# Two-layer transformer block: in every attention turn VectorE, not GpSimd, adds up the second parts of query blocks 6 and 7

## The chip, the cores and the metric

The kernel runs on one core of a Trainium2 chip. A core has five engines that work in parallel, each through its own instruction queue in order: TensorE (matrix products; PE in the profile, its weight loads PEld), VectorE (DVE), ScalarE (ACT), GpSimd (POOL) and SyncE (SP, which issues transfers here). They tell each other of finished work through semaphores. The metric is the device time of one execution in microseconds.

## The reference

The reference computes two transformer layers on 4 sequences of 1024 tokens with 128 features. The change touches only the attention of the first layer: 16 heads of width 64, four of them sharing one key and value head, rotary position encoding on queries and keys, a causal mask, and a softmax over the keys.

```python
q = _apply_rope(q, cos, sin)
k = _apply_rope(k, cos, sin)
qg = q.reshape(b, HKV, G, s, D)
scores = jnp.einsum('bkgqd,bkpd->bkgqp', qg, k) * scale
scores = jnp.where(causal, scores, jnp.float32(-1e+30))
probs = jax.nn.softmax(scores, axis=-1)
out = jnp.einsum('bkgqp,bkpd->bkgqd', probs, v).reshape(b, H, s, D)
```

After the attention come a mixture of 8 experts with two choices per token, and in the second layer a selective scan and a second mixture of experts with a capacity per expert. Between them stand layer norms with a shift, scale and gate from a conditioning vector.

## The kernel before

**Turns.** The attention goes through 16 turns, one for each sequence and key head (`GROUPS`; turn g). A turn treats 8 query blocks of 128 tokens for the 4 heads that share the key head. It has two passes. The first pass (steps `s1`) multiplies queries and keys on TensorE, and VectorE takes the row maximum of each result (line 879: one custom instruction and a short read-out of its accumulator). The second pass (steps `s2`) computes the scores again, transposed, for one block of keys and one of queries with all four heads: two matmuls of 512 columns (lines 749 and 750) that also take the maximum off. ScalarE writes their exponentials into one of 9 buffers `prob` (line 983, step `exp2`). GpSimd masks the diagonal blocks (line 1020). TensorE multiplies `prob` with the values (line 766, steps `pv`).

**Sums.** The softmax needs the sum over the keys. The blocks of one query block form runs: `RUNS` has ten, numbered 0 to 9; query blocks 0 to 5 are one run each, query blocks 6 and 7 are two each, split into the keys 0 to 3 (runs 6 and 8) and the rest (runs 7 and 9). The `prob` buffers of a run are added up into one of two buffers `acc`: the first two by line 1030, each further one by line 1033. TensorE then multiplies `acc` by ones (line 778, steps `sum`), which sums over the 128 partitions. At a pair of query blocks ScalarE takes the inverse and VectorE scales the output (line 909, steps `take`).

**Who adds.** `by_vector(g, n)` says whether VectorE adds run n of turn g (line 897) or GpSimd does (lines 1030 and 1033). In the kernel before it is VectorE in the last turn for the odd runs, and GpSimd in all other cases.

**Rotary work.** For a later turn the queries and keys are projected (line 715) and rotated: VectorE shuffles neighbours into the buffer `other` (line 851) and multiplies the projection by the cosine (852); GpSimd multiplies `other` by the sine (1004); VectorE adds the two (856, step `join_rot`); ScalarE copies the sum (962 or 965), and VectorE takes the rest that the copy lost (866 or 869, step `split`).

**Order.** `attention_plan()` gives each step a place on a common axis of turns and sorts; every engine walks this one list and does its own part, so each queue has a fixed order. The second pass of turn g stands beside the first pass of turn g + 1 and the rotary work of turn g + 2. An `exp2` step stands 0.012 of a turn behind its `s2` step (`LAG_EXP2`), on ScalarE, GpSimd and VectorE alike.

**Banks.** TensorE writes all scores and projections into a ring of 6 PSUM banks. A table made ahead from the plan gives every step the bank that will have been free longest, and TensorE waits for the engine that reads the bank's former content: VectorE for row maxima and rotary sums, ScalarE for exponentials. In the names of the trace, `first_h` is the layer's input, `ring` these banks, `x` and `k` the rotated queries and keys, `neg_m` the row maxima and `mask` the mask that goes into them.

Of the kernel before, what the change touches and what calls it, by code (L numbers as in the profile page):

```python
# [356 lines left out]
GROUPS = BATCH * HKV  # L357
# [19 lines left out]
def runs():  # L377

    out = []
    for batch in BATCHES:  # L380
        for qb in dict.fromkeys(qb for qb, _ in batch):
            out.append([unit for unit in batch if unit[0] == qb])
    return out


RUNS = runs()
# [75 lines left out]
def attention(nc, sems, a, h_t, attn_t, wo, ident, eps, zeros, stats, mv, mod_t, gates, slots_in, sorted_in, by_token, slots_zero):  # L462
# [3 lines left out]
    with ExitStack() as ctx:  # L466
# [76 lines left out]

        def by_vector(g, n):

            return g == GROUPS - 1 and n % 2 == 1

        bank, before, had, held = {}, {}, [None] * NBANK, [-1.0] * NBANK
        had[0:TPB // 4] = [("turn", 0, n) for n in range(TPB // 4)]
        for at, step in timed:  # L550
            kind, key = step[0], step[1:]
            if kind in HOLD:
                n = 2 if kind == "s1" and key[2] * P >= BANK else 1
# [17 lines left out]
            elif kind == "split":  # L571
                g, r = key
# [11 lines left out]
            elif kind == "rows":  # L584
                g, c = key
                rows_pe.add(key), shift_act.add(key)
                for _ in range(G):
                    rows_in[g % 2][c].add(key)
            elif kind == "s2":
                s2_pe.add(key)  # L590
            elif kind == "exp2":
                g, unit = key[0], key[1:]
                s2_exp.add(key)
                if unit[0] == unit[1]:
                    causal.add(key)
                if unit != RUNS[RUN_OF[unit]][0]:
                    if by_vector(g, RUN_OF[unit]):
                        turned.add(key)
                    else:
                        summed.add(key)  # L600
            elif kind == "pv":
                pv_pe.add(key)
            elif kind == "sum":
                sum_pe.add(key)
            elif kind == "norm":
                log_l.add(key), inv_act.add(key)
            elif kind == "take":
                o_norm.add(key)
            elif kind == "out":
                wo_pe.add(key), wo_scale.add(key), added.add(key)  # L610
            elif kind == "again":
                x_again.add(key[0])
# [31 lines left out]
        def added_up(g, unit):  # L644

            if by_vector(g, RUN_OF[unit]):
                return turned.sem, turned.at[(g,) + unit]
            return summed.sem, summed.at[(g,) + unit]
# [344 lines left out]
        def gpsimd(e):  # L993
            e.memset(zeros[:, :, :], 0.0).then_inc(by_pool, 1)
            e.wait_ge(by_pool, 1)
            for step in plan:
# [15 lines left out]
                elif kind == "exp2":  # L1012
                    g, unit = key[0], key[1:]
                    i, n = unit_order[key], RUN_OF[unit]
                    run = RUNS[n]
                    tile = prob[i % NPROB]
                    e.wait_ge(s2_exp.sem, s2_exp.at[key])
                    if unit[0] == unit[1]:

                        e.affine_select(tile[:, :], tile[:, :], [[0, G], [1, P]], ALU.is_ge, 0.0, base=0,  # L1020
                                        channel_multiplier=-1).then_inc(causal.sem, 1)
                        e.wait_ge(causal.sem, causal.at[key])
                    if unit == run[0] or by_vector(g, n):
                        continue
                    m = sum_order[g, n]
                    total = acc[m % NACC]
                    if unit == run[1]:
                        acc_free(e, m)
                        first = prob[unit_order[(g,) + run[0]] % NPROB]
                        e.tensor_tensor(total[:, :], first[:, :], tile[:, :], ALU.add).then_inc(summed.sem, 1)  # L1030
                    else:
                        e.wait_ge(summed.sem, summed.at[key] - 1)
                        e.tensor_tensor(total[:, :], total[:, :], tile[:, :], ALU.add).then_inc(summed.sem, 1)  # L1033
                elif kind == "add":
                    b, n = key
                    tile = b * TPB + n
                    e.wait_ge(wo_scale.sem, wo_scale.at[key])
                    if n == 0:
                        e.wait_ge(x_again.sem, x_again.at[b])
                    e.tensor_tensor(x[:, tile, :], x[:, tile, :], scaled[:, n % 2, :], ALU.add).then_inc(added.sem, 1)  # L1040
# [2477 lines left out]
```

## Time and profile before

| | us |
|---|---|
| median of 3 runs (1734.8 to 1736.2) | 1735.3 |
| the profiled execution | 1734.2 |
| its span, from the first to the last instruction | 1732.5 |
| TensorE busy | 1479.0 (85%) |
| VectorE busy | 1234.9 (71%) |
| GpSimd busy | 1156.9 (67%) |
| ScalarE busy | 796.2 (46%) |

An engine is busy while it works on data, not while it waits or issues transfers. The attention covers about three fifths of the span; the rest are the experts, the scan and the second experts, in which other engines are the busiest. Busy shares over the whole span mix these stages. In the rows of a timeline the first number is the start in us from the begin of the span, the second the duration, then come engine, line, operation, output and inputs; in brackets stands the idle time of the engine just before and what ended it. Starts of neighbouring instructions can overlap by some 0.1 us, since an engine begins the next one while the last one drains.

### The profile page before, as it was taken

To read this page: it belongs to the slowest core of one execution; us is meant where nothing else is said; L and a number is where in the kernel's file an instruction comes from. 1 tells how busy PE (TensorE), PEld (TensorE's weight loads), DVE (VectorE), ACT (ScalarE), POOL (GpSimd) and SP (SyncE) were. 2 spreads that over 40 slices of the span, in tenths; PEclk is the share of its full clock that TensorE was granted. 3 is DMA by queue.
4 is the path that set the end of the run, shared out by engine and by line. 5 is a ranking of instruction groups with operands and counts; after the bars stand their busy time and mean duration, and the time that the engine had idled before them with its cause. 6 is when DMAs were issued, how large, how long until landed. Compare 5 with 4: busy or idle time off the path is not lost. (4 is left out here: it accounts for less than half of the span.)

```text
span 1732.5 us, 26909 instructions
## 1 busy us (share of the span) xinstructions
PE 1479.0 (85%) x8683; PEld 986.3 (57%) x8683; DVE 1234.9 (71%) x2834; ACT 796.2 (46%) x1384; POOL 1156.9 (67%) x1023
## 2 busy tenths in 40 slices
PE   4799899999999999999999999989976646544994
PEld 3355556666555655555755657888853313313994
DVE  6976766666776666776677644666469998996774
ACT  2146444335445345544344443535466766532441
POOL 3277677677777577777577754465667565877774
PEclk7599999999999999999999999999978878675997
DMA  6253343323331311312212203024466454533336
GB/s 176 60 109 75 77 96 74 86 59 92 83 86 39 84 37 38 74 44 64 53 38 58 55 13 91 7 65 114 113 171 158 124 140 126 135 113 115 91 94 176
DMA packets 129234, 151.72 MB, mean 88 GB/s; under 512 B 15828, under 2 KB 88928, under 8 KB 128713
## 3 DMA queue, kind: packets, MB, share of 16 engines
q1 hardware_dynamic: 121928, 135.40, 32.4%
q0 software_dynamic: 7168, 14.62, 2.7%
q8 instruction: 71, 1.16, 0.3%
q14 instruction: 67, 0.54, 0.1%
HBM read 65.56 MB, written 34.21 MB: 58 GB/s over the span
## 5 line engine op out<-in xcount | busy, mean ns | idle before, releaser
L879 DVE CUSTOM_DVE_ANT_0 ring<-ring,mask 128x128 f32<-128x128 f32 (+7 forms) x512 | 384.5, 769 | 196.9 <-PE ring L733 131.0
L983 ACT ACTIVATE prob<-ring 128x512 f32<-128x512 f32 x576 | 317.2, 598 | 300.6 <-PE ring L750 299.2
L1033 POOL TENSOR_TENSOR acc<-acc,prob 128x512 f32<-128x512 f32 x263 | 336.4, 1279 | 88.3 <-ACT prob L983 67.2
L766 PE MATMUL ps_o<-prob,v 128*64 128x256 f32 x2304 | 281.6, 386 | 0.8 <-issue 0.7
L749 PE MATMUL ring<-x,k 128*128 128x512 f32 x576 | 263.9, 458 | 5.4 <-ACT prob L983 5.4
L750 PE MATMUL ring<-x,k 128*128 128x512 f32 x576 | 227.1, 394 | 0.0
L766 PEld LDWEIGHTS ps_o<-prob,v 128*64 128x64 f32 x2304 | 154.3, 137 | 97.6 <-issue 30.8
L1030 POOL TENSOR_TENSOR acc<-prob 128x512 f32<-128x512 f32 x139 | 178.0, 1281 | 44.9 <-ACT prob L983 43.4
L3073 POOL TENSOR_TENSOR hc<-st,m_crep 128x1024 f32<-128x1024 f32 x64 | 149.7, 2341 | 77.9 <-DVE st L2759 67.7
L1004 POOL TENSOR_TENSOR other<-other,sin 128x512 f32<-128x512 f32 x96 | 122.3, 1274 | 88.7 <-DVE ring L852 88.6
L749 PEld LDWEIGHTS ring<-x,k 128*128 128x128 f32 x576 | 107.9, 187 | 90.1 <-issue 57.0
L1020 POOL TENSOR_SCALAR_AFFINE_SELECT prob<-prob 128x512 f32<-128x512 f32 x128 | 81.7, 638 | 77.2 <-ACT prob L983 77.2
L732 PE MATMUL ring<-k,x 64*128 64x320 f32 (+3 forms) x256 | 108.4, 448 | 25.4 <-ACT prob L983 13.4
L732 PEld LDWEIGHTS ring<-k,x 64*128 64x128 f32 x256 | 46.2, 190 | 132.1 <-issue 56.8
L750 PEld LDWEIGHTS ring<-x,k 128*128 128x128 f32 x576 | 108.7, 189 | 19.5 <-issue 7.0
L733 PE MATMUL ring<-k,x 64*128 64x320 f32 (+3 forms) x256 | 110.0, 455 | 0.0
L735 PE MATMUL ring<-k,x 128*128 128x128 f32 (+3 forms) x256 | 81.1, 360 | 23.6 <-DMA x<-other 9.8
L778 PE MATMUL ps_l<-acc,v_one 128*64 128x256 f32 x576 | 87.5, 381 | 1.2 <-POOL acc L1033 1.1
L2745 DVE TENSOR_TENSOR m_ps_bu<-x_rep,m_ps_b 128x512 f32<-128x512 f32 x128 | 82.8, 679 | 3.0 <-ACT m_ps_b L3029 2.7
L987 ACT ACTIVATE ps_l<-ps_l 128x512 f32<-128x512 f32 x64 | 37.2, 582 | 97.1 <-PE ps_l L778 97.1
L1317 POOL DMA_INDIRECT slots_in<-attn_t,f_slot x64 | 67.6, 1057 | 21.2 <-issue 16.4
L2759 DVE TENSOR_TENSOR_SCAN st<-da,st,m_ps_bu 128x512 f32<-128x512 f32 x64 | 81.4, 1272 | 0.1
(427 smaller groups left out, 3051.5 us busy)
## 6 DMA issues: line engine op xcount, KB each, us to landing
x<-other SPq DMA_DIRECT2D x256, 128.0 KB, 2.3
x_rep<-u_mem SPq DMA_DIRECT2D x64, 512.0 KB, 4.6
x<-rot SPq DMA_DIRECT2D x128, 128.0 KB, 2.3
sorted_in<-zeros SPq DMA_DIRECT2D x3, 1548.0 KB, 10.4
e_sorted<-sorted_in SPq DMA_DIRECT2D x18, 258.0 KB, 3.2
sorted_out<-e_hid SPq DMA_DIRECT2D x18, 256.0 KB, 2.4
slots_in<-zeros SPq DMA_DIRECT2D x2, 2192.0 KB, 13.6
c_rows<-slots_in SPq DMA_DIRECT2D x16, 274.0 KB, 3.0
```

Of the source, the lines that this page charges most:

```text
L732: e.matmul(ps[:, 0, :], x1[g % 2][0:D, h, qs], k1[g % 3][0:D, 0:n // 2], start=True, stop=True)
L733: mm = e.matmul(ps[:, 1, :], x2[g % 2][D:P, h, qs], k1[g % 3][D:P, n // 2:n], start=True, stop=True)
L749: e.matmul(banks(step, BANK), k1[g % 3][:, ks], x1[g % 2][:, :, qs], start=True, stop=False)
L750: e.matmul(banks(step, BANK), k2[g % 3][:, ks], x2[g % 2][:, :, qs], start=False, stop=True).then_inc(s2_pe.sem, 1)
L766: mm = e.matmul(ps_o[s * D:(s + 1) * D, qb % 2 * 2 * P:(qb % 2 + 1) * 2 * P], v[g % 2][:, kb, :], prob[i % NPROB][:, s * 2 * P:(s + 1) * 2 ...
L778: mm = e.matmul(ps_l[s * D:(s + 1) * D, qb % 2 * 2 * P:(qb % 2 + 1) * 2 * P], v_one[:, :], of[:, s * 2 * P:(s + 1) * 2 * P], start=run[0][ ...
L879: e.tensor_tensor_reduce(ps, ps, mask, 1.0, -3.0 * NEG, ALU.add, ALU.min, neg_m[g % 2][:, c, h, qb % QPC:qb % QPC + 1]).then_inc(s1_max.se ...
L983: e.activation(prob[i % NPROB][:, :], banks(("s2",) + key, BANK), ACT.Exp, scale=-1.0).then_inc(s2_exp.sem, 1)
L1004: e.tensor_tensor(other[i][:, :], other[i][:, :], sin[:, cc], ALU.mult).then_inc(rotated.sem, 1)
L1030: e.tensor_tensor(total[:, :], first[:, :], tile[:, :], ALU.add).then_inc(summed.sem, 1)
L1033: e.tensor_tensor(total[:, :], total[:, :], tile[:, :], ALU.add).then_inc(summed.sem, 1)
L3073: e.tensor_tensor(hc[(b * NG + g) % NHC][:, over], st[r][:, over], crep[b % 2][:, over], ALU.mult).then_inc(hc_pool.sem, 1)
```

## The change

One function differs:

```diff
         def by_vector(g, n):
 
-            return g == GROUPS - 1 and n % 2 == 1
+            return n % 2 == 1 if g == GROUPS - 1 else len(RUNS[n]) > 1 and n % 2 == 1 and RUNS[n][0][1] > 0
```

The last turn stays as it was. In every other turn the odd runs that begin at a key block above 0 go to VectorE: run 7 (query block 6, keys 4 to 6, two adds) and run 9 (query block 7, keys 4 to 7, three adds). The semaphores follow: TensorE's sum and ScalarE's reuse of the `prob` buffers wait for VectorE's counter instead of GpSimd's. The masks stay with GpSimd.

VectorE, where the adds of run 7 land in turns 3, 5, 7 and so on (`acc` is the sum, `prob` the exponentials, `ring` the score banks, `other` and `rot` rotary buffers; in brackets the semaphores waited for). Before:

```order
L856 TENSOR_TENSOR ring<-ring,other 128x512 [waits rot_pool]
L851 STREAM_SHUFFLE other<-ring 128x512 [waits q_in05,proj_pe]
L852 TENSOR_TENSOR ring<-ring,cos 128x512
L879 ISA ring,neg_m<-ring,mask 128x2x384 [waits s1_pe]
L879 ISA neg_m 128x1
L869 TENSOR_TENSOR rot<-ring,other 128x512 [waits hi_act]
```

And after the change, at the same place:

```order
L856 TENSOR_TENSOR ring<-ring,other 128x512 [waits rot_pool]
L897 TENSOR_TENSOR acc<-prob 128x512 [waits sum_pe,s2_exp]
L897 TENSOR_TENSOR acc<-acc,prob 128x512 [waits rot_dve,causal]
L851 STREAM_SHUFFLE other<-ring 128x512 [waits q_in05,proj_pe]
L852 TENSOR_TENSOR ring<-ring,cos 128x512
L879 ISA ring,neg_m<-ring,mask 128x2x384 [waits s1_pe]
L879 ISA neg_m 128x1
L869 TENSOR_TENSOR rot<-ring,other 128x512 [waits hi_act]
```

This is place A in the rows below. Two adds now stand between a rotary sum and the next shuffle; the second waits for the mask (`causal`). A row maximum is the fourth instruction behind them.

VectorE, where the adds of run 9 land, after the change (before, the three rows of line 897 are not there):

```order
L897 TENSOR_TENSOR acc<-prob 128x512 [waits sum_pe,s2_exp]
L897 TENSOR_TENSOR acc<-acc,prob 128x512 [waits rot_dve,s2_exp]
L851 STREAM_SHUFFLE other<-ring 128x512 [waits k_lo,proj_pe]
L852 TENSOR_TENSOR ring<-ring,cos 128x512
L879 ISA ring,neg_m<-ring,mask 128x2x448 [waits s1_pe]
L879 ISA neg_m 128x1
L879 ISA ring,neg_m<-ring,mask 128x1024 [waits s1_pe]
L879 ISA neg_m 128x1
L856 TENSOR_TENSOR ring<-ring,other 128x512 [waits rot_pool]
L897 TENSOR_TENSOR acc<-acc,prob 128x512 [waits rot_dve,causal]
L851 STREAM_SHUFFLE other<-ring 128x512 [waits q_in11,proj_pe]
```

Two adds stand ahead of one shuffle (place B) and the third ahead of the next (place C).

GpSimd, the same stretch of a turn, from the mask of query block 6 to that of query block 7. Before:

```order
L1030 TENSOR_TENSOR acc<-prob 128x512 [waits sum_pe,s2_exp]
L1020 AFFINE_SELECT prob<-prob 128x512 [waits s2_exp]
L1033 TENSOR_TENSOR acc<-acc,prob 128x512 [waits acc_pool,causal]
L1004 TENSOR_TENSOR other<-other,sin 128x512 [waits rot_dve]
L1030 TENSOR_TENSOR acc<-prob 128x512 [waits sum_pe,s2_exp]
L1033 TENSOR_TENSOR acc<-acc,prob 128x512 [waits acc_pool,s2_exp] x2
L1030 TENSOR_TENSOR acc<-prob 128x512 [waits sum_pe,s2_exp]
L1033 TENSOR_TENSOR acc<-acc,prob 128x512 [waits acc_pool,s2_exp]
L1004 TENSOR_TENSOR other<-other,sin 128x512 [waits rot_dve]
L1020 AFFINE_SELECT prob<-prob 128x512 [waits s2_exp]
L1033 TENSOR_TENSOR acc<-acc,prob 128x512 [waits acc_pool,causal]
```

And after:

```order
L1020 AFFINE_SELECT prob<-prob 128x512 [waits s2_exp]
L1004 TENSOR_TENSOR other<-other,sin 128x512 [waits rot_dve,causal]
L1030 TENSOR_TENSOR acc<-prob 128x512 [waits sum_pe,s2_exp]
L1033 TENSOR_TENSOR acc<-acc,prob 128x512 [waits acc_pool,s2_exp] x2
L1004 TENSOR_TENSOR other<-other,sin 128x512 [waits s2_exp,rot_dve]
L1020 AFFINE_SELECT prob<-prob 128x512 [waits s2_exp]
```

The five adds of runs 7 and 9 are gone; masks, rotary products and the adds of run 8 keep their order.

## Rows read from the trace of the kernel before

**Rows 1.** Busy time by stretch, 100 to 1000 us: instructions, clock, DMA share, GB/s.

```profile
100.00:1000.00 900.00, 866.74 (x5186) 540.23 (x5184) 619.82 (x1499) 414.89 (x788) 655.83 (x595) 1.00 0.31 67
```

**Rows 2.** Table of waits, 100 to 1000 us: total us, times, longest.

```profile
DVE ring L879 <- PE ring L733: 123.1, 116, 2.9
...
DVE ring L856 <- POOL other L1004: 4.3, 13, 0.3
...
PEld ps_l L778 <- POOL acc L1033: 0.3, 1, 0.3
```

**Rows 3.** Page, costliest groups, GpSimd adds: busy us, mean ns, idle before.

```profile
L1033 POOL TENSOR_TENSOR acc<-acc,prob 128x512 f32<-128x512 f32 x263 | 336.4, 1279 | 88.3 <-ACT prob L983 67.2
```

**Rows 4.** Timeline, VectorE, turn 7, place A: start us, us, instruction, idle before.

```profile
560.12 0.73 DVE L856 TENSOR_TENSOR ring<-ring,other 128x512 f32<-128x512 f32 x1
...
560.90 0.74 DVE L851 STREAM_SHUFFLE other<-ring 128x512 f32<-128x512 f32 x1
...
566.07 0.69 DVE L869 TENSOR_TENSOR rot<-ring,other 128x512 fp32r<-128x512 f32 x1 [0.71 <-ACT other L965]
566.67 1.22 DVE L879 CUSTOM_DVE_ANT_0 ring<-ring,mask 128x1024 f32<-128x1024 f32 x1
567.81 0.14 DVE L879 DVE_READ_ACCUMULATOR2_ANT neg_m<- 128x1 f32 x1
...
569.99 0.97 DVE L879 CUSTOM_DVE_ANT_0 ring<-ring,mask 128x768 f32<-128x768 f32 x1 [1.25 <-PE ring L733]
```

**Rows 5.** Timeline, GpSimd, turn 7, place A.

```profile
560.86 0.63 POOL L1020 TENSOR_SCALAR_AFFINE_SELECT prob<-prob 128x512 f32<-128x512 f32 x1
```

**Rows 6.** Timeline, VectorE, adds of the last turn.

```profile
1025.98 0.69 DVE L897 TENSOR_TENSOR acc<-prob 128x512 f32<-128x512 f32 x1 [0.28 <-ACT prob L983]
1026.78 0.69 DVE L897 TENSOR_TENSOR acc<-acc,prob 128x512 f32<-128x512 f32 x1
...
1035.35 0.99 DVE L897 TENSOR_TENSOR acc<-prob 128x512 f32<-128x512 f32 x1 [1.26 <-ACT prob L983]
1036.45 1.57 DVE L897 TENSOR_TENSOR acc<-acc,prob 128x512 f32<-128x512 f32 x1
```

**Rows 7.** Timeline, GpSimd, last turn, beside two of those adds.

```profile
1035.16 0.64 POOL L1020 TENSOR_SCALAR_AFFINE_SELECT prob<-prob 128x512 f32<-128x512 f32 x1
1035.88 1.58 POOL L1033 TENSOR_TENSOR acc<-acc,prob 128x512 f32<-128x512 f32 x1
```

**Rows 8.** Timeline, TensorE weight loads, turn 7, place A.

```profile
568.25 0.19 PEld L749 LDWEIGHTS ring<-x,k 128*128 128x128 f32 x1
```

**Rows 9.** Timeline, VectorE, turn 7, places B and C.

```profile
571.51 0.01 DVE L851 LOAD_MASK_SELECT other<-ring  x1 [0.50 <-PE ring L715]
...
573.75 0.14 DVE L879 DVE_READ_ACCUMULATOR2_ANT neg_m<- 128x1 f32 x1
574.65 1.23 DVE L879 CUSTOM_DVE_ANT_0 ring<-ring,mask 128x1024 f32<-128x1024 f32 x1 [0.76 <-PE ring L733]
...
576.45 0.73 DVE L851 STREAM_SHUFFLE other<-ring 128x512 f32<-128x512 f32 x1
...
578.86 0.08 DVE L879 DVE_READ_ACCUMULATOR2_ANT neg_m<- 128x1 f32 x1
```

**Rows 10.** Timeline, GpSimd, turn 7, place C.

```profile
575.97 0.63 POOL L1020 TENSOR_SCALAR_AFFINE_SELECT prob<-prob 128x512 f32<-128x512 f32 x1 [1.46 <-ACT prob L983]
```

**Rows 11.** Timeline, TensorE weight loads, turn 7, places B and C.

```profile
574.88 0.41 PEld L715 LDWEIGHTS ring<-first_h,wq 128*128 128x128 f32 x2
...
579.81 0.09 PEld L740 LDWEIGHTS ring<-ident,neg_m 128*16 128x16 f32 x1
```

**Rows 12.** Timeline, TensorE, turn 14, its last sum.

```profile
1018.12 0.65 PE L778 MATMUL ps_l<-acc,v_one 128*64 128x256 f32 x4 [0.40 <-POOL acc L1033]
```

**Rows 13.** Timeline, VectorE, turns 1 and 14, at place A.

```profile
193.06 0.69 DVE L869 TENSOR_TENSOR rot<-ring,other 128x512 fp32r<-128x512 f32 x1 [2.82 <-ACT other L965]
...
1006.79 1.23 DVE L879 CUSTOM_DVE_ANT_0 ring<-ring,mask 128x1024 f32<-128x1024 f32 x1 [3.13 <-PE ring L733]
```

## The prediction

> **What bounds the kernel now.** I read the table of busy time by stretches first. The attention fills the span from about 77 to 1062 us. From 100 to 1000 us TensorE is busy 866.7 of 900 us (96%) at the full granted clock of 1.00, VectorE 619.8 (69%), GpSimd 655.8 (73%) and ScalarE 414.9 (46%) [rows 1]. So TensorE sets this stage, with 33 us idle, and the two engines between which the change moves work both have about three tenths of their time free. Next the table of waits. VectorE's row maxima wait for the first scores (123.1 us on the commonest line). The waits on GpSimd are nearly nothing: TensorE's weight loads waited 0.3 us for its sums, VectorE 4.3 us for its rotary products [rows 2]. Its adds are slow (263 of the commoner kind, 1.28 us each [rows 3]), but hardly anyone waits for them. What the change takes off GpSimd is therefore worth close to nothing by itself. What counts is what it puts into VectorE's queue, since VectorE works in order and TensorE gets its score banks back from it.
>
> The turns repeat: at the place that matters, turns 2 to 13 show the same offsets to a few hundredths of a microsecond. I worked through the end of turn 7, from 559 to 580 us, where its moved adds land, in the timeline of each engine.
>
> **The change part by part.** In 15 of the 16 turns five adds go from GpSimd to VectorE (two for keys 4 to 6 of query block 6, three for keys 4 to 7 of block 7), 75 in all. GpSimd loses 75 x 1.28 = 96 us, off the path. VectorE gains 75 x 0.69 = 52 us (0.69 is an add that ran alone [rows 6]); at 69% busy that would fit, if each add stood where VectorE idles. They come at three places of a turn.
>
> Place A, the two adds of block 6. They stand between the rotary sum at 560.12 and the shuffle at 560.90 [rows 4], where VectorE has no idle time: the shuffle starts as the sum ends. The first add can start when the sum's slot is over, about 560.8. Beside it GpSimd masks the diagonal block, until 560.86 + 0.63 = 561.49 [rows 5]. What an add costs on VectorE is shown by the last turn, where this is already done: 0.69 alone, and 0.99 for the one at 1035.35 [rows 6], which ran beside a mask on GpSimd (1035.16 to 1035.80 [rows 7]). One that ran beside a GpSimd add took 1.57 [rows 6], and that GpSimd add 1.58 instead of 1.28 [rows 7]. I take 0.99, the row of the same pair of operations; the ends are 0.69 and 1.57. The second add needs the first one's result. Such a pair starts 0.80 apart where the first took 0.69 (1025.98 and 1026.78 [rows 6]), so 0.11 after its end; the masked block is there by then. The first add ends at 561.79, the second starts at 561.90, and the next instruction follows 0.60 later, as it does after the 0.69 operation at 566.07 [rows 4]. The shuffle starts at 562.50, not 560.90: VectorE is 1.60 late (1.30 with 0.69, 2.18 with 1.57).
>
> The Trainium skill (SBUF — State Buffer, section "Who interferes with whom") says that a VectorE instruction with two SBUF inputs and a GpSimd instruction that reads SBUF exclude each other: the one that starts second waits until the other is done. By that rule the first add would wait for the end of the mask and end at 561.49 + 0.69 = 562.18, VectorE would be 1.99 late, and the sum below 21.6 instead of 16.5 us. The trace agrees in kind, but the add of 0.99 ended 0.15 sooner than a full wait until 1035.80 would have it.
>
> What is queued behind the adds: the shuffle, a rotary product, a row maximum, and the next rotary sum, which ScalarE copies. VectorE's instruction at 566.07 waits 0.71 for that copy [rows 4]. So this idle time does not absorb the lateness; the copy is late by the same amount. The row maximum at 566.67, read out at 567.81 + 0.14 = 567.95 [rows 4], goes to 569.55. TensorE loads weights for a second score into the banks that this maximum frees at 568.25 [rows 8]. The margin is 0.30, so TensorE stands still for 1.60 - 0.30 = 1.30 us (1.00 to 1.88). Part of this falls already on an earlier second score, which needs the bank of the row maximum ahead; it is the same lateness, not a further one. Then VectorE catches up: its row maximum at 569.99 waits 1.25 us for TensorE today [rows 4] and is set by TensorE again. All that comes after is counted from TensorE's later clock, so the 1.30 stays.
>
> Place B, two adds of block 7, follows that maximum. VectorE idles 0.50 before the shuffle at 571.51 [rows 9], so two adds (0.80 + 0.60) make it about 0.9 late. GpSimd has by then only a rotary product before it that itself waits for VectorE, so no stretch. The row maximum read out at 573.75 + 0.14 = 573.89 [rows 9] frees the bank of a projection whose weights load at 574.88 [rows 11]: margin 0.99, so the lateness is hidden by 0.1. The next maximum idles 0.76 for TensorE [rows 9], which ends it. Without this cover (both adds stretched to 0.99) it would cost 0.5 a turn.
>
> Place C, the last add. It stands before the shuffle at 576.45 [rows 9] and must wait for the mask of the last block, 575.97 + 0.63 = 576.60 [rows 10]; with an add's 0.60 behind, the shuffle starts at about 577.3, 0.86 late, and so does the row maximum read out at 578.86 + 0.08 = 578.94 [rows 9]. The transposition that takes its bank loads at 579.81 [rows 11], margin 0.87. That is hidden with nothing to spare; I take 0, the other end being 0.5 a turn. The last sum of the turn is ready about 0.5 earlier than from GpSimd, but TensorE waits for it only in turn 14, where there is no rotary work (0.40 idle at 1018.12 [rows 12]).
>
> Sum: turns 0 and 2 to 13 pay 1.30 each (turn 0 taken like the others). In turn 1 VectorE waits 2.82 us for ScalarE's copy at this place, for another reason than its own lateness, and in turn 14 its row maximum waits 3.13 for TensorE [rows 13]; both absorb it, and turn 14 gains 0.4. 13 x 1.30 - 0.4 = 16.5 us. The ends of place A give 12.6 and 24.0; with B and C open as well 24.0 + 13 x (0.5 + 0.5) = 37. Against the profiled execution (1734.2, its span 1732.5) that is 1750.7; the median of the runs shown lies 1.1 above it, so 1751.8.
>
> **The rivals.** What a measurement of this kernel can tell from no change is about 0.2%, 3.5 us.
> 1. No difference. TensorE's stall would have to be absorbed: if the adds slip into slots that I take as full, or ScalarE's copy does not follow VectorE's lateness, the stall is 0.2 us a turn or less, and the time 1735 to 1738. For it: 33 us of TensorE's time are idle [rows 1], and the margin of 0.30 comes from a single load. Against it: turns 2 to 13 all have this margin.
> 2. Faster. GpSimd's queue is five adds shorter in a turn, its masks come sooner, the buffers that exponentials write to are free sooner, and TensorE gets its second scores' banks back earlier. If a third of TensorE's 33 us of idle time hung on that, 11 us would go: 1724. It decides if GpSimd's adds hold up exponentials. Against it: GpSimd's adds waited for, 0.3 us, and its rotary products, 4.3 us [rows 2].
> 3. Slower still: places B and C open as well. Their margins (0.99 and 0.87 against 0.9 and 0.86) are so thin that a stretch of 0.3 from work that GpSimd still has there decides. Price: 13 x 0.5 = 6.5 us for one, 13 for both: 1758 to 1765. For it: an add that meets GpSimd runs 0.3 to 0.9 longer [rows 6]. Against it: GpSimd waits for VectorE at both.
> That the change does not do what it says is no rival: the 75 adds stand in VectorE's queue and are gone from GpSimd's.
>
> **How the numbers follow.** Forecast (a stall at place A alone, 1748 to 1759) 0.62; rival 3 0.20; rival 1 0.10; rival 2 0.08. So slower 0.82, same 0.10, faster 0.08. The range from 1740 to 1764 holds the forecast and nearly all of rival 3; it leaves out rivals 1 and 2.
>
> **What would show it.** In the changed trace turns 0 and 2 to 13 are 1.3 us longer each, and the stages after the attention unchanged. The first add of place A takes about 1 us, the four others 0.69. The weight load of the second score after query block 6's last sum waits for a row maximum of VectorE, where now it waits for nothing. GpSimd's busy time is down by 96 us. I am wrong if the turns keep their length (rival 1), shrink (rival 2), or if TensorE also waits for VectorE at the projection of place B or the transposition of place C (rival 3).

## The result and the profile after

The changed kernel takes 1755.0 us (median of 4 runs), the kernel before 1735.05: a ratio of 1.0119 with a 95% interval of 1.0099 to 1.0139, so 17 to 24 us slower. Forecast were 1751.8, in a range from 1740 to 1764. The profiled executions are 1754.0 and 1734.2 us long.

The page of the changed kernel: first the busy time of each engine, then the groups that answer to [rows 3] or are new among the costly ones (busy us, mean ns, idle just before and what ended it).

```profile
PE 1486.4 (85%) x8683; PEld 987.8 (56%) x8683; DVE 1281.3 (73%) x2909; ACT 798.3 (46%) x1384; POOL 1073.2 (61%) x948
...
L1033 POOL TENSOR_TENSOR acc<-acc,prob 128x512 f32<-128x512 f32 x218 | 278.9, 1279 | 83.7 <-ACT prob L983 67.7
...
L749 PE MATMUL ring<-x,k 128*128 128x512 f32 x576 | 265.0, 460 | 20.1 <-DVE neg_m L879 14.9
...
L1030 POOL TENSOR_TENSOR acc<-prob 128x512 f32<-128x512 f32 x109 | 139.8, 1283 | 48.8 <-ACT prob L983 47.4
...
L1020 POOL TENSOR_SCALAR_AFFINE_SELECT prob<-prob 128x512 f32<-128x512 f32 x128 | 89.0, 695 | 78.5 <-ACT prob L983 78.4
```

GpSimd has 45 and 30 adds less, 96 us by their mean; its masks have become 7 us longer, and its busy time falls by 83.7 us. VectorE has 46 us more. And the matmuls of the second scores on TensorE now stand idle 14.9 us for row maxima of VectorE (`neg_m`), where before none did (only weight loads, 24 times and 6.9 us in all). The table of waits from 100 to 1000 us says how often (total us, times, longest; PEld are the weight loads):

```profile
PEld ring L749 <- DVE neg_m L879: 30.9, 50, 1.7
...
PE ring L749 <- DVE neg_m L879: 14.9, 13, 1.2
...
DVE acc L897 <- POOL prob L1020: 7.0, 14, 0.5
...
DVE ring L856 <- POOL other L1004: 4.3, 13, 0.3
```

The thirteen waits of the matmuls are one in each of turns 0 and 2 to 13, 1.25 us in turn 0 and 1.13 to 1.15 in the others. VectorE waits 0.53 us for a mask in each of turns 1 to 13 (and 0.18 once in turn 0), and as little for rotary products as before [rows 2].

Turn 7 at place A in the changed kernel, VectorE (start, duration, instruction, idle before), against [rows 4]:

```profile
571.21 0.73 DVE L856 TENSOR_TENSOR ring<-ring,other 128x512 f32<-128x512 f32 x1
571.85 0.68 DVE L897 TENSOR_TENSOR acc<-prob 128x512 f32<-128x512 f32 x1
573.05 0.69 DVE L897 TENSOR_TENSOR acc<-acc,prob 128x512 f32<-128x512 f32 x1 [0.53 <-POOL prob L1020]
...
573.67 0.73 DVE L851 STREAM_SHUFFLE other<-ring 128x512 f32<-128x512 f32 x1
...
578.78 0.69 DVE L869 TENSOR_TENSOR rot<-ring,other 128x512 fp32r<-128x512 f32 x1 [0.66 <-ACT other L965]
579.39 1.22 DVE L879 CUSTOM_DVE_ANT_0 ring<-ring,mask 128x1024 f32<-128x1024 f32 x1
580.52 0.14 DVE L879 DVE_READ_ACCUMULATOR2_ANT neg_m<- 128x1 f32 x1
...
582.33 0.97 DVE L879 CUSTOM_DVE_ANT_0 ring<-ring,mask 128x768 f32<-128x768 f32 x1 [0.88 <-PE ring L733]
```

The same place on GpSimd, against [rows 5]:

```profile
571.87 1.15 POOL L1020 TENSOR_SCALAR_AFFINE_SELECT prob<-prob 128x512 f32<-128x512 f32 x1 [1.10 <-ACT prob L983]
```

And the two second scores that wait for VectorE: TensorE's matmul, and of the later one the weight load, against [rows 8].

```profile
575.97 0.50 PE L749 MATMUL ring<-x,k 128*128 128x512 f32 x1 [1.15 <-DVE neg_m L879]
```

```profile
580.72 0.19 PEld L749 LDWEIGHTS ring<-x,k 128*128 128x128 f32 x1 [0.23 <-DVE neg_m L879]
```

From the rotary sum to the shuffle it was 560.90 - 560.12 = 0.78 us, now it is 573.67 - 571.21 = 2.46: VectorE is 1.68 late. The wait of 0.66 for ScalarE's copy is still there, so this idle time absorbed next to nothing. TensorE stands 1.15 at the first of the two scores. The turn is 1.24 longer (60.13 against 58.89 us between the first exponentials of turns 7 and 8). Outside the attention the two profiles differ by less than 0.3 us.

### The profile page after: what moved, and what is told of

It is laid out like the page before. It is cut to its first block and busy times, and to the rows that moved or that the text cites. A ratio compares the mean times of both kernels' runs of the same rounds, so it can differ in the third digit from the quotient of the medians.

```text
span 1752.3 us, 26984 instructions
## 1 busy us (share of the span) xinstructions
PE 1486.4 (85%) x8683; PEld 987.8 (56%) x8683; DVE 1281.3 (73%) x2909; ACT 798.3 (46%) x1384; POOL 1073.2 (61%) x948
## 3 DMA queue, kind: packets, MB, share of 16 engines
q8 instruction: 71, 1.16, 0.3%
## 5 line engine op out<-in xcount | busy, mean ns | idle before, releaser
L1033 POOL TENSOR_TENSOR acc<-acc,prob 128x512 f32<-128x512 f32 x218 | 278.9, 1279 | 83.7 <-ACT prob L983 67.7
L749 PE MATMUL ring<-x,k 128*128 128x512 f32 x576 | 265.0, 460 | 20.1 <-DVE neg_m L879 14.9
L1030 POOL TENSOR_TENSOR acc<-prob 128x512 f32<-128x512 f32 x109 | 139.8, 1283 | 48.8 <-ACT prob L983 47.4
L1020 POOL TENSOR_SCALAR_AFFINE_SELECT prob<-prob 128x512 f32<-128x512 f32 x128 | 89.0, 695 | 78.5 <-ACT prob L983 78.4
```

Source lines behind the costliest of these rows:

```text
L749: e.matmul(banks(step, BANK), k1[g % 3][:, ks], x1[g % 2][:, :, qs], start=True, stop=False)
```

## The experiments

The theory: VectorE is late at place A, the row maxima behind it free their banks late, and TensorE, which sets this stage, stands still for what exceeds a margin. The rivals: the loss goes with VectorE's added work wherever it stands; places B and C lose too; and, on the other side, what GpSimd is spared is worth something. All intervals are 95%, and each ratio is to runs of the kernel before taken beside it (medians 1735.05, 1735.6 and 1736.4 us on three occasions). "Attention" is the time between the starts of its first and last exponential, "half clock" the number of spells in it, of 3.4 us each (one of the four of "after, again" lasts 6.8), in which TensorE's granted clock was 0.50.

| kernel | ratio to before (interval) | turn 7, us longer | attention, us | half clock |
|---|---|---|---|---|
| before | 1 | 0 | 978.2 | 1 |
| after | 1.0119 (1.0099 to 1.0139) | 1.24 | 998.1 | 2 |
| after, again | 1.0114 (1.0095 to 1.0133) | 1.27 | 1003.4 | 4 |
| run 7 only | 1.0132 (1.0115 to 1.0149) | 1.27 | 1000.1 | 3 |
| run 9 only | 1.0010 (0.9993 to 1.0026) | 0.05 | 976.7 | 0 |
| thin adds | 1.0029 (1.0010 to 1.0049) | 0.25 | 982.7 | 1 |
| half adds at place A | 1.0078 (1.0060 to 1.0095) | 0.73 | 988.6 | 1 |
| moved A | 1.0095 (1.0075 to 1.0116) | 1.14 | 995.1 | 2 |
| moved A, thin run 8 | 1.0034 (1.0010 to 1.0057) | 0.27 | 983.6 | 2 |
| GpSimd thin | 0.9984 (0.9969 to 0.9998) | 0.01 | 977.8 | 1 |

**Each run alone.** Two kernels, each with one of the two runs on VectorE in turns 0 to 14.

```diff
-            return n % 2 == 1 if g == GROUPS - 1 else len(RUNS[n]) > 1 and n % 2 == 1 and RUNS[n][0][1] > 0
+            return n % 2 == 1 if g == GROUPS - 1 else n == 7
```

> Only run 7 (block 6, two adds a turn, place A) goes to VectorE in turns 0 to 14; run 9 stays on GpSimd. Place theory (TensorE waits for row maxima that place A makes late): the whole loss is here, turns longer by 1.1 to 1.3 us, time 1751 to 1756. Load rival (the loss goes with the work added to VectorE): two fifths of 20 us, 1743. Rival of places B and C: a loss of 4 us or less.

```diff
+            return n % 2 == 1 if g == GROUPS - 1 else n == 9
```

> Only run 9 (block 7, three adds a turn, places B and C) goes to VectorE. Place theory: margins of 0.99 and 0.87 us hide a lateness of about 0.9; turns keep 58.9 us, time 1733 to 1738. Load rival: three fifths of 20 us, 1747. Rival of places B and C: 1741 to 1748 and weight loads that wait for VectorE at the projection or the transposition.

Run 7 alone, two adds a turn: 1757.9 us, a little above what was expected. Run 9 alone, three adds a turn: 1737.0 against 1735.6, no difference that can be told. Its turns 2 to 13 keep their length to 0.1 us, but for turn 4, in which the kernel before has its spell of half clock. Only turn 0 is 0.6 longer. So the whole loss belongs to the two adds of place A; the load rival and the rival of places B and C fall.

**Work or wait.** The waits of the five adds remain, their work is nearly gone.

```diff
-                    e.tensor_tensor(acc[m % NACC][:, :], of[:, :], tile[:, :], ALU.add).then_inc(turned.sem, 1)
+                    w = BANK if g == GROUPS - 1 else 8
+                    e.tensor_tensor(acc[m % NACC][:, 0:w], of[:, 0:w], tile[:, 0:w], ALU.add).then_inc(turned.sem, 1)
```

> All five adds stand in VectorE's queue with their waits, but cover 8 of 512 columns in turns 0 to 14 (the sums of the other columns are left out). If the work at place A makes the lateness: the wait for the mask alone leaves the shuffle about 0.6 us late instead of 1.7, margins 0.52 and 0.30, a stall of 0.1 to 0.35 us a turn, 1736 to 1740. If the wait for GpSimd's mask makes it, whatever the add's length: 1750 or more.

Measured: 1741.7, most turns 0.25 longer (within 0.1 to 0.35 us; the time is 1.7 above the range). VectorE at place A of turn 7 in this kernel, and GpSimd's mask:

```profile
562.00 0.73 DVE L856 TENSOR_TENSOR ring<-ring,other 128x512 f32<-128x512 f32 x1
562.64 0.16 DVE L898 TENSOR_TENSOR acc<-prob 128x8 f32<-128x8 f32 x1
563.34 0.17 DVE L898 TENSOR_TENSOR acc<-acc,prob 128x8 f32<-128x8 f32 x1 [0.54 <-POOL prob L1021]
...
563.45 0.73 DVE L851 STREAM_SHUFFLE other<-ring 128x512 f32<-128x512 f32 x1
```

```profile
562.67 0.64 POOL L1021 TENSOR_SCALAR_AFFINE_SELECT prob<-prob 128x512 f32<-128x512 f32 x1 [1.11 <-ACT prob L984]
```

These rows part the lateness of 1.68 us into three. From the sum to the shuffle it is 1.45 here, 0.67 more than before: that is the wait for the mask, with adds of only 8 columns. From the sum to the start of the second add it is 563.34 - 562.00 = 1.34 here and 573.05 - 571.21 = 1.84 with full adds. The 0.50 between them is the mask, which takes 1.15 instead of 0.64 beside a full first add. The remaining 0.51 is the second add's own length.

**Half the work at place A.** Only run 7, and 256 columns of 512 instead of 8.

```diff
-                    e.tensor_tensor(acc[m % NACC][:, :], of[:, :], tile[:, :], ALU.add).then_inc(turned.sem, 1)
+                    w = BANK if g == GROUPS - 1 else BANK // 2
+                    e.tensor_tensor(acc[m % NACC][:, 0:w], of[:, 0:w], tile[:, 0:w], ALU.add).then_inc(turned.sem, 1)
```

> Only run 7 on VectorE, and its two adds cover 256 of 512 columns in turns 0 to 14 (the other half of these sums is left out). Place theory: the lateness of the row maximum grows with the adds' length, 0.67 us at 8 columns and 1.68 at 512, so about 1.15 here, and past its margin each 0.1 us costs 0.1: turns 0.7 to 0.8 us longer than before, time 1745 to 1749. If the loss comes from the place of the two waits in the queue and not from the work: 1755 or 1740, as with 512 or 8 columns.

Measured: 1749.3, just above the range, and most turns 0.70 to 0.76 longer. VectorE's rotary sum of turn 7 and the shuffle behind the adds:

```profile
565.29 0.73 DVE L856 TENSOR_TENSOR ring<-ring,other 128x512 f32<-128x512 f32 x1
...
567.23 0.73 DVE L851 STREAM_SHUFFLE other<-ring 128x512 f32<-128x512 f32 x1
```

From one to the other it is 567.23 - 565.29 = 1.94, so VectorE is 1.16 late. A lateness of 0.67, 1.16 and 1.68 goes with turns longer by 0.25, 0.73 and 1.24 to 1.27: past a margin of 0.41 to 0.44 the turn grows one for one with the lateness.

**Another place.** The adds of run 7 get a step of their own, `vadd`, behind the next rotary sum.

```diff
+    for g in range(GROUPS - 1):
+        order += [(g + 1.76, ("vadd", g) + unit) for unit in RUNS[7][1:]]
     return sorted(order, key=lambda item: item[0])
...
-                elif kind == "exp2" and key in turned.at:
+                elif kind == "vadd" or kind == "exp2" and key in turned.at and not moved(key):
```

> As the changed kernel, but the two adds of run 7 stand behind the next rotary sum, where VectorE waits 0.7 us for ScalarE's copy, instead of ahead of the shuffle. Place theory: 1.4 us of adds less 0.7 us of idle leave the row maximum 0.7 late, margin 0.30, so 0.35 to 0.45 us a turn, 1739 to 1742. Load rival: the same work, so 1755 as the changed kernel.

This expectation missed: 1751.7 instead of 1739 to 1742, turn 7 longer by 1.14 instead of 0.4, and so nearer to what the load rival expected. VectorE, GpSimd and TensorE of that turn:

```profile
573.24 0.68 DVE L907 TENSOR_TENSOR acc<-prob 128x512 f32<-128x512 f32 x1
574.02 1.58 DVE L907 TENSOR_TENSOR acc<-acc,prob 128x512 f32<-128x512 f32 x1
```

```profile
573.63 1.42 POOL L1040 TENSOR_TENSOR acc<-prob 128x512 f32<-128x512 f32 x1 [2.01 <-ACT prob L993]
575.20 1.55 POOL L1043 TENSOR_TENSOR acc<-acc,prob 128x512 f32<-128x512 f32 x1
```

```profile
575.66 0.65 PE L788 MATMUL ps_l<-acc,v_one 128*64 128x256 f32 x4 [0.16 <-DVE acc L907]
...
577.46 0.50 PE L759 MATMUL ring<-x,k 128*128 128x512 f32 x1 [0.48 <-DVE neg_m L889]
```

The second add ran beside GpSimd's adds of run 8 and took 1.58; those took 1.42 and 1.55 instead of 1.28. The late add then held up TensorE at the sum, and the late row maximum at the second score. I had counted VectorE's idle time at the new place and not what GpSimd does there. The next kernel tests that: the adds stay at the new place, and GpSimd's adds of run 8 get 8 columns.

```diff
-                        e.tensor_tensor(total[:, :], first[:, :], tile[:, :], ALU.add).then_inc(summed.sem, 1)
+                        w = 8 if g < GROUPS - 1 and n == 8 else BANK
+                        e.tensor_tensor(total[:, 0:w], first[:, 0:w], tile[:, 0:w], ALU.add).then_inc(summed.sem, 1)
```

> As moved_A, but GpSimd's three adds of run 8 cover 8 of 512 columns (most of that sum is left out), so that they hardly run beside VectorE's adds. If moved_A lost because its second add met GpSimd's add of run 8 (1.58 instead of 0.69 us): the add is back at 0.69, the sum no longer waits for it, the row maximum is 0.7 late against a margin of 0.30, turns 0.3 to 0.45 us longer than before, 1740 to 1744. If the new place itself costs the time: 1749 to 1753 again.

Measured: 1740.25, within the range; most turns 0.2 to 0.3 longer, somewhat less than expected. VectorE's pair in turn 7, and the second score behind the row maximum:

```profile
567.24 0.68 DVE L907 TENSOR_TENSOR acc<-prob 128x512 f32<-128x512 f32 x1
568.02 0.69 DVE L907 TENSOR_TENSOR acc<-acc,prob 128x512 f32<-128x512 f32 x1
```

```profile
570.56 0.19 PEld L759 LDWEIGHTS ring<-x,k 128*128 128x128 f32 x1 [0.40 <-DVE neg_m L889]
```

The add is back at 0.69, and the sum no longer waits. So moved A lost most of its time, 0.87 of 1.1 us a turn, by the meeting of the two engines; 0.2 to 0.3 remain with the place in VectorE's queue. The same instructions on VectorE make the attention 17 us longer or 5, by what GpSimd does beside them, and that does not fit the load rival.

**GpSimd's relief alone.** The kernel before with GpSimd's five adds at 8 columns.

```diff
+                        w = 8 if g < GROUPS - 1 and n in (7, 9) else BANK
```

> The kernel before, with GpSimd's five adds of runs 7 and 9 at 8 of 512 columns in turns 0 to 14 (most of these sums is left out): the relief of GpSimd without the load on VectorE. If GpSimd's adds hold up nobody: 1733 to 1737. If TensorE's idle time hangs on them: down to 1724.

Measured: 1733.2 against 1736.4. GpSimd is busy 1080.2 us instead of 1156.9, but no turn from 0 to 13 is shorter by more than 0.15 us; the end of the attention gains 0.6, where TensorE waited for GpSimd's last sum of turn 14. The attention as a whole is 0.3 us shorter. Over the whole kernel the interval stays just below 1, so 0.3 to 5.4 us may have been gained; 0.6 of that is seen at the end of the attention, and where the rest would lie is not shown. The 11 us of rival 2 are not there.

**The changed kernel again.**

> The changed kernel once more, beside the others on one chip: 1753 to 1757; the turns 1.1 to 1.3 us longer, and a spell of half clock in turn 1 as in the first trace if the long wait there brings it about.

1757.3 us, ratio 1.0114: the result holds, at the upper end of what was expected. Turns 2, 3, 7, 9, 10, 11 and 13 are longer by 1.25 to 1.30 each. Turns 1, 8 and 12 are longer by 6.4, 3.2 and 3.3; in and around them lie its four spells of half clock, at 141, 192, 605 and 865 us. The one at 192 lasts 6.8 us and begins inside the long wait of turn 1 (3.65 us, until 192.82), so the spell that was expected there came.

## Why the prediction held, and where its steps missed

**TensorE sets the stage, GpSimd's time is worth next to nothing: held.** Turns grow by what TensorE stands still, and GpSimd's relief alone shortened none of turns 0 to 13 by more than 0.15 us; the 11 us of rival 2 are out. GpSimd's busy time fell by 83.7 us and not by 96, in part because its masks became longer.

**Place A as the only place that loses: held** for turns 2 to 13. Run 9 alone, with places B and C, costs nothing there. The forecast left margins of 0.09 and 0.01 us. In run 9 only, counted from the first exponential of turn 8, the shuffles of B and C start 0.77 and 0.81 later than before, where 0.9 and 0.86 were forecast. So the margins of 0.99 and 0.87 just held; that the second did was luck as much as reading.

**The lateness at place A: nearly right in size (1.60 forecast, 1.68 measured), wrong in its make-up.** The forecast had the first add stretched to 0.99 by the mask and the second start at once. In the trace the first add starts 0.02 ahead of the mask and keeps its 0.68; the mask is stretched to 1.15, and the second add waits 0.53 for it. What failed is the choice of the row: my own times had the add at 560.8 and the mask at 560.86, so the add first, yet I took its 0.99 from a pair in which the mask had begun 0.19 ahead [rows 6, 7]. In turn 0 the mask does come first, by 0.13, and there the add is stretched as forecast:

```profile
121.45 0.64 POOL L1020 TENSOR_SCALAR_AFFINE_SELECT prob<-prob 128x512 f32<-128x512 f32 x1 [1.11 <-ACT prob L983]
```

```profile
121.58 1.05 DVE L897 TENSOR_TENSOR acc<-prob 128x512 f32<-128x512 f32 x1
```

That the lateness was nearly right all the same is in part luck. In turn 7 the add ended at 571.85 + 0.68 = 572.53, and 0.49 of the mask's own 0.63 remained after it. The Trainium skill's rule (SBUF — State Buffer, "Who interferes with whom") is that whichever of two such instructions starts second waits for the first. The trace agrees in kind; a full wait would have left 0.63. With the order of the two as I had it, the rule gave 1.99 for the lateness; with the order that the trace shows, the mask would end at 572.53 + 0.63 = 573.16 and the lateness be 1.82, against the 1.68 measured.

**The stall: 1.30 forecast, 1.24 to 1.27 measured.** Two small misses nearly cancel. The lateness was 0.08 larger. And the margin that I read at a weight load, 0.30, was not all of it; the experiments with 8, 256 and 512 columns give 0.41 to 0.44. Here loads run ahead of their matmuls (568.25 and 568.49 before). At the later second score the matmul comes only 1.18 later after the rotary sum than before (580.76 - 571.21 = 9.55 against 568.49 - 560.12 = 8.37) and takes 0.46 instead of 0.40, though its load comes 1.38 later; the matmul behind the pair comes 1.25 later. Most of the stall (1.15) falls on the earlier score, as the text allowed.

**Turn 1: missed.** I let VectorE's wait for ScalarE absorb the lateness there. But in turn 1 a first score of TensorE waited for the row maximum of place A already before the change, so it had no margin at all. (Why there and not in the other turns is not shown; the table of banks is the likely reason.) The matmul in question, before and after (start, duration, idle before):

```profile
187.98 0.46 PE L732 MATMUL ring<-k,x 64*128 64x448 f32 x1 [1.97 <-DVE neg_m L879]
```

```profile
192.81 0.47 PE L732 MATMUL ring<-k,x 64*128 64x448 f32 x1 [3.63 <-DVE neg_m L879]
```

The wait grows by 1.66, all of VectorE's lateness. I looked only at the place that cost something in the other turns.

**Turn 0, taken like the others: missed by 0.9.** It is 2.2 longer; run 9 alone costs it 0.6 and run 7 alone 1.4. Run 9's part stands in the traces. In turn 0 alone VectorE has the statistics of a layer norm behind the two adds of place B (line 835), and ScalarE waits for them ahead of an exponential: 3.70 us in run 9 only against 2.94 before. TensorE in turn waits for that exponential 1.92 us (at 139.62) against 1.15 (at 138.60).

**The clock: not in the forecast.** The stretches that hold turns 1 and 4 in the kernel before (instructions, granted clock, DMA share, GB/s at the end):

```profile
139.89:205.03 65.14, 58.52 (x340) 35.14 (x338) 42.46 (x99) 32.44 (x65) 45.08 (x41) 1.00 0.41 84
...
322.80:398.78 75.98, 72.98 (x464) 49.44 (x462) 47.61 (x123) 28.26 (x55) 48.71 (x49) 0.98 0.33 70
```

The same turns in the changed kernel, and one spell of half clock in its turn 1:

```profile
141.85:211.54 69.69, 61.70 (x342) 37.00 (x340) 45.54 (x104) 32.52 (x64) 39.60 (x35) 0.95 0.39 78
...
331.85:407.25 75.40, 71.46 (x464) 48.67 (x462) 50.68 (x128) 28.41 (x55) 43.12 (x43) 1.00 0.33 71
```

```profile
193.60:197.00 3.40, 3.40 (x20) 1.73 (x16) 1.47 (x3) 0.00 (x0) 0.00 (x0) 0.50 0.69 154
```

Turn 1 is 4.55 longer, of which the wait is 1.66; the other 2.9 are put down to its two spells at half clock, at 142.4 and 193.6. Of the second this can be read: the matmuls from the end of the wait to the next second score take 193.21 to 197.20, 3.99 us, where before they took 188.38 to 190.69, 2.31, so 1.68 longer. Turn 4 comes out 0.6 shorter, because the kernel before has such a spell there and this execution of the changed one has none.

**The sum.** The attention is 20.0 us longer in the two profiles (998.14 - 978.16), like the medians. By the rows: 13 waits of 1.15 make 14.9; some 0.1 a turn at the later score 1.2; the wait in turn 1 1.7; turn 0's part from run 9 0.6; one spell of half clock more than before about 1.7 (by the 1.68 above, an estimate); the end of turn 14 gains 0.5. That is 19.6. Against the forecast's 16.5 stand the first, the second and the last of these terms, 15.6; what lay above is turns 0 and 1 and the clock, some 4 us that the forecast had at nothing and that its range happened to hold.

## What to carry to other kernels

Spare time in an engine's share says nothing of where an inserted instruction stands: price it by the queue behind it, down to the first instruction that another engine waits for, and by the margin at that wait. Read the margin in every turn or stage that differs, since a buffer plan can leave one of them with none. When work goes from one engine to another, look at what the old engine still does beside the new place: with two adds at one and the same place the attention was 17 us longer or 5, by that alone.

## What the runs showed of the hardware that I had not expected

Where VectorE's add of two SBUF tiles met a GpSimd operation on SBUF, the one that began second took longer: a mask from 0.64 to 1.15 beside an add that began 0.02 earlier, an add from 0.69 to 1.58 beside a GpSimd add that began 0.39 earlier. Beside an add of 8 columns the mask kept its 0.64.

TensorE's granted clock fell from 1.00 to 0.50 (2.4 to 1.2 GHz) for spells of about 3.4 us inside an attention that is otherwise at full clock. The spell at 193.6 in the changed kernel begins under 1 us after the idle time of 3.63 us above. The kernel before has one at 337.5, behind an idle time of 1.89 us, but none behind its wait of 1.97 in turn 1. Over all ten profiles that wait of turn 1 is the clearest case. In the four in which it lasted 3.13 to 3.66 us (after, after again, run 7 only, half adds) a spell began inside it or within 0.8 us of its end. With 2.63 us (thin adds) none came, and with 1.96 or 1.97 us one came in two profiles of five (both of moved A). So a new stall can cost more than its own length: the long one was followed by a spell every time, and what decides after the short ones was not settled. The two profiles of the changed kernel have two spells and four, and their attentions differ by 5.2 us.
